# Constants first, rows in the columns' load, and a new order of steps in a Mamba-2 plus ternary-FFN layer

### What is the reference?

```python
x = x + layernorm(mamba2(layernorm(x)))        # in_proj, conv of 4 taps, silu, scan over time, gate, out_proj
x = x + layernorm(ffn(layernorm(x)))           # ternary W1, exact gelu, ternary W2
# mamba2, per core 2 sequences of 512 tokens, d_model 256, 8 heads of 64, state 128
z, xBC, dt = split(u @ in_proj_w.T)
xBC = silu(conv4(xBC) + conv_b)
dt  = softplus(dt + dt_bias);  A = -exp(A_log)
S_t = exp(dt_t * A) * S_(t-1) + (x_t * dt_t) B_t;   y_t = S_t C_t + D * x_t
y   = rmsnorm(y * silu(z)) * norm_w;   out = y @ out_proj_w.T
# ffn
w_t = clip(round(W / mean|W|), -1, 1)
out = gelu(x @ W1_t.T + b1) @ W2_t.T + b2
```

### Which lines change?

The three rows `dt_bias`, `A_log` and `D` are no longer loaded by a broadcasting transfer of their own; the host repeats them for the 128 partitions inside `cols`. The two small loads of `b2` move from ScalarE's queue to the end of SyncE's. The constants are set in another order: `ones` first, then `ident`, and the steps that need only one of them wait for it alone. "warm" multiplies `ones` by `ones` rather than `ident` by the triangles, six times rather than eight, and the two "keep" matmuls are gone. `ORDER` is a new list throughout.

```diff
-CONSTS = 15
+CONSTS = 13
-WARMS = 8
+WARMS = 6
 ORDER = [
-    ("add tap1", 11), ("warm", 0), ("ln1", 0), ("x state", 7), ("uT hi", 0), ("store", 1), ("warm", 1),
-    ("tap1", 10), ("u", 0), ("a log", 0), ("x state", 3), ("ln1", 1), ("ln1 pow", 0), ("ln1 pow", 1),
-    ("w hi", 0), ("warm", 2), ("warm", 3), ("warm", 4), ("scale state", 7), ("uT hi", 1), ("uT lo", 0),
-    ("u", 1), ("uT lo", 1), ("store", 0), ("w hi", 1), ("w hi", 2), ("w lo", 0), ("w lo", 1), ("uT", 0),
-    ("ln1", 2), ("ln1", 3), ("warm", 5), ("warm", 6), ("tap0", 0), ("wdt lo", 0), ("u", 2), ("tap1", 11),
-    ("taps", 0), ("uT", 1), ("u", 3), ("uT lo", 2), ("conv in", 0), ("wdt hi", 0), ("store", 2),
...
+    ("warm", 0), ("warm", 1), ("warm", 2), ("warm", 3), ("a log", 0), ("ln1", 0), ("warm", 4), ("ln1", 1),
+    ("ln1 pow", 0), ("warm", 5), ("u", 0), ("ln1 pow", 1), ("uT", 0), ("u", 1), ("uT hi", 0), ("w hi", 0),
+    ("uT lo", 0), ("w hi", 1), ("w lo", 0), ("uT", 1), ("conv in", 0), ("uT hi", 1), ("conv in", 1), ("wdt hi", 0),
+    ("w hi", 2), ("uT lo", 1), ("conv in", 2), ("w lo", 1), ("ln1", 2), ("conv in", 3), ("conv in", 4), ("tap0", 0),
...
 ]
...
         @block.gpsimd
         def _(pool):
+            nc.gpsimd.memset(ones[:], 1.0).then_inc(ones_set, 1)
             nc.gpsimd.memset(ident[:], 0.0).then_inc(consts, 1)
             nc.gpsimd.memset(mhalf[:], -0.5).then_inc(consts, 1)
+            pool.wait_ge(consts, 2)
+            nc.gpsimd.affine_select(out=ident[:], in_=ident[:], compare_op=ALU.not_equal, fill=1.0,
+                                    base=0, pattern=[[-1, P]], channel_multiplier=1).then_inc(ident_set, 1)
...
             def ln1_pow(n):
-                pool.wait_ge(consts, CONSTS)
+                pool.wait_ge(consts, 2)
                 rstd(ln1_ve, ln1_rstd, ve1, rs1, n)
...
         @block.scalar
         def _(act):
             act.dma_start(colp[:], cols).then_inc(w_ld["cols"], 16)
-            act.dma_start(rowp[:], rows.partition_broadcast(P)).then_inc(w_ld["rows"], 16)
-            for row in (0, 32):
-                act.dma_start(b2f[row:row + 1], b2).then_inc(w_ld["b2"], 16)
...
             def wdt_high(_):
                 act.wait_ge(w_ld["wdt"], 16)
-                act.wait_ge(consts, CONSTS)
+                act.wait_ge(consts, 3)
...
             def a_log(_):
                 use(EXP_LN)
-                act.wait_ge(w_ld["rows"], 16)
+                act.wait_ge(w_ld["cols"], 16)
...
             def uT(n):
                 if n == 0:
-                    pe.wait_ge(consts, CONSTS)
+                    pe.wait_ge(ident_set, 1)
...
             def warm(n):
 
-                pe.wait_ge(consts, CONSTS)
+                pe.wait_ge(ones_set, 1)
                 after_last_user(pe, pE_users, ("warm", n))
-                nc.tensor.matmul(pE[:, 0:2 * P], ident[:], tri[:].rearrange("p a t -> p (a t)"), start=True, stop=True).then_inc(warm_ps, 1)
-
-            def keep(n):
-
-                pe.wait_ge(consts, CONSTS)
-                pe.wait_ge(taps_done, CONV_BANK.index(BANKS) + 1)
-                nc.tensor.matmul(pY[:, 0:2 * P], ident[:], tri[:].rearrange("p a t -> p (a t)"), start=True, stop=True)
...
+                wide = ones[:].unsqueeze(1).to_broadcast([P, 2, P])
+                nc.tensor.matmul(pE[:, 0:2 * P].rearrange("p (a t) -> p a t", a=2), ones[:], wide,
+                                 start=True, stop=True).then_inc(warm_ps, 1)
```

More of the change, by code:

```diff
@@ L31 @@
 SP_STEPS = 15
-WARMS = 8
+WARMS = 6
 ORDER = [
[7 rows of a table removed]
[L45 to L103, removed]
-    ("hidden hi", 0), ("hidden hi", 1), ("ffn stats", 2), ("ln2 pow", 0), ("up", 8), ("hidden hi v", 12),
-    ("gate square", 6), ("gate hi", 6), ("mask G", 6), ("hidden lo v", 12), ("gelu", 2), ("gelu", 3), ("up", 9),
[3 rows of a table removed]
-    ("gate pow", 2), ("hidden lo v", 15), ("skip", 6), ("attn pow", 1), ("hidden hi", 4), ("hidden hi", 5),
-    ("mask G", 7), ("add inter", 6), ("gate square", 7), ("residual", 0), ("gelu", 6), ("gelu", 7), ("down", 8),
-    ("down", 9), ("skip", 7), ("hidden lo", 0), ("hidden hi", 6), ("u2T", 3), ("hidden hi", 7), ("ln2 pow", 1),
-    ("hidden lo", 2), ("add inter", 7), ("u2", 2), ("u2T hi", 2), ("gelu", 8), ("attn pow", 2), ("ffn pow", 0),
-    ("hidden hi", 8), ("gelu", 9), ("residual", 1), ("hidden lo", 4), ("ln2 pow", 2), ("ffn stats", 3),
-    ("gelu", 10), ("hidden hi", 9), ("hidden hi", 10), ("u2", 3), ("down", 10), ("down", 11), ("gelu", 11),
-    ("hidden hi", 11), ("u2T hi", 3), ("up", 12), ("up", 13), ("gelu", 12), ("gelu", 13), ("up", 14),
-    ("up", 15), ("gate pow", 3), ("hidden lo", 6), ("attn pow", 3), ("ffn out", 3), ("ffn pow", 1),
-    ("hidden lo", 8), ("down", 12), ("down", 13), ("residual", 2), ("gelu", 14), ("ln2 pow", 3),
-    ("residual", 3), ("hidden lo", 10), ("down", 14), ("down", 15), ("gelu", 15), ("ffn pow", 2),
-    ("ffn pow", 3),
@@ new lines @@
+    ("warm", 0), ("warm", 1), ("warm", 2), ("warm", 3), ("a log", 0), ("ln1", 0), ("warm", 4), ("ln1", 1),
[9 rows of a table added]
+    ("add tap1", 2), ("softplus exp", 0), ("conv in", 9), ("wout lo", 0), ("silu", 0), ("silu", 1), ("softplus", 2),
+    ("conv in", 10), ("softplus", 3), ("tap0", 6), ("softplus", 4), ("z silu", 0), ("add tap1", 3), ("softplus", 5),
+    ("softplus", 6), ("softplus", 7), ("z", 1), ("tap0", 7), ("softplus", 8), ("softplus", 9), ("softplus", 10),
+    ("silu", 2), ("softplus", 11), ("softplus", 12), ("silu", 3), ("softplus", 13), ("conv in", 11), ("softplus", 14),
@@ new lines @@
+    ("z silu", 1), ("step decay", 0), ("dt floor", 0), ("w1", 0), ("sums", 0), ("z", 2), ("log dt", 0),
+    ("sum exps", 0), ("log dt rows", 0), ("add tap1", 4), ("xT", 0), ("z silu", 2), ("head sums", 0), ("x token", 0),
+    ("add tap1", 5), ("z", 3), ("tap1", 6), ("dt decay", 0), ("split sums", 0), ("silu", 4), ("tap1", 7),
+    ("diff rhs", 0), ("xT", 1), ("taps", 3), ("z silu", 3), ("head sums", 1), ("silu", 5), ("diff rhs", 1), ("z", 4),
+    ("diff lhs", 0), ("x state", 0), ("diff", 0), ("split sums", 1), ("add tap1", 6), ("conv in", 12), ("decay", 0),
@@ new lines @@
+    ("tap0", 8), ("tap1", 8), ("diff", 1), ("B and G", 0), ("decay", 1), ("B G copy", 0), ("diff", 2), ("x token", 1),
+    ("mask G", 0), ("B and G", 1), ("decay", 2), ("diff rhs", 2), ("mix", 0), ("tap0", 9), ("state", 0), ("tap1", 9),
+    ("conv in", 13), ("B G copy", 1), ("new state", 0), ("x state", 1), ("abs sum", 1), ("taps", 4), ("add tap1", 7),
+    ("diff", 3), ("inter", 1), ("decay", 3), ("chunk decay", 0), ("diff lhs", 1), ("skip", 0), ("abs sums", 1),
+    ("diff", 4), ("diff lhs", 2), ("inter decay", 1), ("intra", 0), ("diff rhs", 3), ("decay", 4), ("scale state", 1),
@@ new lines @@
+    ("tap0", 10), ("w2", 0), ("add tap1", 8), ("diff", 5), ("xT", 2), ("decay", 5), ("B and G", 2), ("mask G", 1),
+    ("x token", 2), ("diff", 6), ("B G copy", 2), ("conv in", 14), ("decay", 6), ("mask G", 2), ("add tap1", 9),
+    ("xT", 3), ("skip", 1), ("y", 0), ("z silu", 4), ("state", 1), ("silu", 6), ("silu", 7), ("z", 5),
+    ("new state", 1), ("x state", 2), ("tap0", 11), ("mix", 1), ("add inter", 1), ("diff", 7), ("z silu", 5),
+    ("gate", 0), ("inter", 2), ("x token", 3), ("diff rhs", 4), ("mix", 2), ("gateT", 0), ("skip", 2), ("intra", 1),
@@ new lines @@
+    ("inter decay", 2), ("decay", 7), ("scale state", 2), ("diff rhs", 5), ("gate square", 0), ("diff", 8), ("y", 1),
+    ("z", 6), ("decay", 8), ("gate", 1), ("gate hi", 0), ("taps", 5), ("B and G", 3), ("intra", 2), ("z silu", 6),
+    ("silu", 8), ("z", 7), ("B G copy", 3), ("silu", 9), ("mask G", 3), ("gate square", 1), ("add inter", 2),
+    ("state", 2), ("gate lo", 0), ("silu", 10), ("silu", 11), ("gate mean", 0), ("gateT", 1), ("new state", 2),
+    ("z silu", 7), ("B and G", 4), ("gate hi", 1), ("y", 2), ("project", 0), ("B G copy", 4), ("mix", 3),
@@ new lines @@
+    ("mask G", 4), ("gate pow", 0), ("diff", 9), ("gate", 2), ("inter", 3), ("decay", 9), ("gate lo", 1),
+    ("gate square", 2), ("skip", 3), ("mix", 4), ("project", 1), ("inter decay", 3), ("diff", 10), ("add inter", 3),
+    ("attn out", 0), ("xT", 4), ("decay", 10), ("intra", 3), ("x token", 4), ("attn stats", 0), ("x state", 4),
+    ("B and G", 5), ("y", 3), ("xT", 5), ("attn pow", 0), ("gate", 3), ("state", 4), ("x token", 5), ("x1", 0),
+    ("skip", 4), ("B G copy", 5), ("gateT", 2), ("new state", 4), ("x state", 5), ("B and G", 6), ("gate hi", 2),
@@ new lines @@
+    ("intra", 4), ("B G copy", 6), ("gate lo", 2), ("gate square", 3), ("mask G", 5), ("diff rhs", 6), ("inter", 5),
+    ("y", 4), ("gate", 4), ("xT", 6), ("skip", 5), ("scale state", 5), ("diff", 11), ("inter decay", 5),
+    ("project", 2), ("decay", 11), ("diff rhs", 7), ("diff lhs", 3), ("mix", 5), ("add inter", 5), ("x token", 6),
+    ("diff", 12), ("gateT", 3), ("decay", 12), ("B and G", 7), ("gate square", 4), ("diff", 13), ("gate mean", 1),
```

(57 more changed lines are left out.)

13 lines of the change are left out of this document (6 added, 7 removed), and 10 rows, old and new, of the table ORDER.

### Where does the old version spend its time?

How to read it: one execution, slowest core, us unless ns; L and a number is a source line. 1 busy time by engine, 2 the same in 40 slices (tenths; PEclk the granted TensorE clock), 3 DMA queues, 4 the chain that set the end, 5 groups by cost and what they waited for, 6 DMA issues and landing times.

```text
span 155.6 us, 3005 instructions; the slowest of 8 cores (145.1 to 155.6 us)
## 1 busy us (share of the span) xinstructions
PE 139.8 (90%) x957; PEld 116.2 (75%) x957; DVE 118.4 (76%) x256; ACT 106.8 (69%) x201; POOL 96.0 (62%) x129
## 2 busy tenths in 40 slices
...
DMA packets 3555, 6.27 MB, mean 40 GB/s; under 512 B 722, under 2 KB 2772, under 8 KB 3284
## 3 DMA queue, kind: packets, MB, share of 16 engines
...
HBM read 5.03 MB, written 1.05 MB: 39 GB/s over the span
## 4 chain that ended last, share of the span: by engine, by line
PE 70%; issue 10%; ACT 7%; POOL 5%; DVE 4%; DVEq 1%; POOLq 1%; ACTq 0%
PE pZ L1407 8%; PE pZ L1305 8%; PE pT L1233 7%; PE pC L1270 6%; PE pY L1381 6%; PE pC L1458 6%; PE pC L1429 5%; PE pG L1369 4%; PE pE L1390 3%; PE pE L1338 3%; PE pE L1469 3%; PE pC L1288 3%; ACT L1029 2%; ACT sz L1095 2%; PE pE L1251 1%
## 5 line engine op out<-in xcount | busy, mean ns | idle before, releaser
L1212 ACT ACTIVATE w_f<-pC,colp 128x256 f32<-128x256 f32 x32 | 13.2, 473 | 10.2 <-PE pC L1429 10.0
L1429 PE MATMUL pC<-wz_hi,w_t 128*128 128x256 f32 x64 | 18.4, 318 | 0.1
L757 DVE SCALAR_TENSOR_TENSOR acc<-pC,colp,acc 128x510 f32<-128x510 f32 (+2 forms) x24 | 16.5, 740 | 1.5 <-ACT acc L1074 0.9
L1429 PE MATMUL pC<-wz_lo,w_t 128*128 128x256 f32 x64 | 17.4, 304 | 0.0
L1458 PE MATMUL pC<-w_t,uTh 128*128 128x256 f32 x56 | 16.0, 315 | 0.0
L1458 PE MATMUL pC<-w_t,uTl 128*128 128x256 f32 x56 | 15.5, 305 | 0.0
L1429 PEld LDWEIGHTS pC<-wz_hi,w_t 128*128 128x128 f32 x64 | 14.0, 219 | 0.8 <-DVE wz_lo L960 0.3
L1429 PEld LDWEIGHTS pC<-wz_lo,w_t 128*128 128x128 f32 x64 | 14.1, 220 | 0.3 <-issue 0.3
L1029 ACT ACT_TABLE_LOAD x10 | 12.8, 1283 | 0.2
L546 POOL TENSOR_TENSOR rsf<-vef,mhalf 128x2 f32<-128x2 f32 x4 | 2.8, 691 | 16.3 <-DVE vef L723 16.3
L603 POOL TENSOR_TENSOR acc<-acc,xbc 128x511 f32<-128x511 f32 x10 | 12.6, 1275 | 0.0
...
## 6 DMA issues: line engine op xcount, KB each, us to landing
...
b2f<-b ACTq DMA_DIRECT2D x2, 1.0 KB
colp<-cols ACTq DMA_DIRECT2D x1, 26.5 KB, 2.9
```

Source lines behind the costliest of these rows:

```text
L757: nc.vector.scalar_tensor_tensor(acc[q % RING][:, tap:L], conv_bank(q)[:, 0:L - tap], colp[:, w:w + 1], acc[q % RING][:, tap:L], ALU.mult, ...
L1212: nc.scalar.activation(hf[q % 2][:, c, :], pF[q % 2][:, c * HALF:(c + 1) * HALF], ACT.Gelu, bias=colp[:, m:m + 1]).then_inc(gelu_ready, 1)
L1429: last = nc.tensor.matmul(pF[q % 2][:, c2 * HALF:(c2 + 1) * HALF], w1_t[:, c, m * P:(m + 1) * P], part[n % 2][:, c, :], start=(c, k) == (0 ...
```

### How fast was the old version?

| | before |
|---|---|
| time, median of 3 runs | 157.42 us (157.36 to 157.95) |
| span of the profiled execution, its slowest core | 155.6 us |
| spans of cores 0 to 5 | 155.3 to 155.6 us, granted TensorE clock 0.826 to 0.827 |
| spans of cores 6 and 7 | 145.9 and 145.1 us, granted clock 0.990 and 0.986 |
| TensorE busy | 139.8 us (90%), 957 matmuls |
| VectorE busy | 118.4 us (76%) |
| ScalarE busy | 106.8 us (69%), 10 table loads of 1283 ns at one line |
| GpSimd busy | 96.0 us (62%) |
| HBM read | 5.03 MB, all in the first 20 us |
| loads of `cols`, `rows`, `b2` (ScalarE's queue) | 26.5, 12.0 and 1.0 KB |

### Faster or slower?

Change in run time: +1.9%.

The changed kernel took 160.85 us (median of 4 runs, 160.33 to 164.71) against 157.5 us before; ratio 1.0188 with a 95% interval from 1.0153 to 1.0223. The kernel is slower, and the time lies outside the predicted range. In some runs neighbouring cores have a lower granted clock than the others and the time is longer (here the run of 164.71 us, cores 6 and 7 at 0.82), so variants are best compared by their runs without it.

What follows compares the result with a forecast made beforehand. TensorE was taken to set the pace from its first convolution matmul to about 149 us. 157.4 less 1.0 (start), 0.4 (warming step) and 0.3 (idle time) made 155.7, moved to 156.2 us for new gaps; range 153.9 to 158.6.

Steps and rivals of the forecast that it cites:

- The start: Up to the first convolution matmul at 12.42 us: starting TensorE's dense stretch sooner gains 0.5 to 1.5 us, say 1.0.
- a dropped warming step: Inside TensorE's dense stretch: one warming step goes, gaining about 0.4 us; the other dropped filling steps only filled idle time.
- the second load of x: Before the second transposition: landed at 8.27 us and was claimed to stay there, limiting how much sooner convolution starts.
- the two terms together: The sooner start of the first convolution matmul, 1.0 us, and the warming step taken out, 0.4 us.
- The new order: Inside TensorE's dense stretch: may close part of 1.2 us of idle time between 30 and 40 us, 0.3 us net.
- gaps that it may open: VectorE and ScalarE are almost full between 30 and 40 us; for new gaps the forecast moved from 155.7 to 156.2 us.
- The way to the other side: TensorE idles about 3 us between the two transpositions, falls to slow level, loses 2 us; with new gaps about 158.3 us.
- The tail: The last 7 us of the kernel, after TensorE's dense stretch: its steps keep their order.

### Why was the prediction wrong?

The forecast was 156.2 us (153.9 to 158.6), 1.2 us faster than the median of 157.4 us; the kernel took 160.85 against 157.5 us.

The main cause of the measured outcome is the new sequence of the steps behind the start. With the changed kernel's start, constants and loads but the old sequence from the first convolution step on, the kernel took 147.3 us; with the new sequence it took 160.85. That is 13.5 us lost to the sequence, and it outweighs the 10 us that everything else in the change gained (157.3 to 147.3 us). The two cancel but for 3.4 us. Of the 10 us some 9 are a higher granted clock and about 1 is work that starts sooner.

**The start was to gain 0.5 to 1.5 us, say 1.0, and a dropped warming step 0.4.** The first convolution matmul came 2.3 us sooner, at 10.10 us rather than 12.42, so the mechanism was right and the matmul's time too small. The mis-sized part is the second load of x, which was said to stay where it was, landing at 8.27 us. Its statistics began at 5.87 us in the changed kernel. The loads alone do not do this. With them changed alone VectorE waited for that load on no core, where before it waited on five of eight, by 0.47 to 1.48 us; but the statistics stood behind the first half's normalisation and began at 6.76 to 8.21 us by core (before 7.25 to 8.27), and the first convolution matmul began at 11.9 to 12.7 us as before. Core 6 with the loads changed alone:

```profile
7.60 0.74 DVE L716 BATCH_NORM_STATS2 st<-X 128x6 f32<-128x256 f32 x2
```

What brings the gain is the load together with VectorE's new order, which takes the second half's statistics ahead of that normalisation. And the 2.3 us did not all become time: among cores with a clock of 0.98 or more, the new start with the old sequence took 1.1 us less than the kernel before (medians 144.3 and 145.4 us), where 1.4 us was forecast for the two terms together.

**The new order was to close 0.3 us of idle time net, with 0.5 us set aside for gaps that it may open.** This is the step that failed: the new order behind the start cost 13.5 us in place of a net loss of 0.2. The forecast named the nearly full VectorE and ScalarE as a risk, but worked out no gap from the new list: it took the list for nearly neutral and compared only TensorE's own sequence. What a list changes is when each of the other engines reaches what TensorE waits for. Cutting the list at two places showed the loss in all three parts: the slowest span rose from 145.2 us with the old sequence behind the new start to 149.5 with the new sequence from the first output projection on (about 80 us), to 155.5 from the first matmul of the scan's decays on (about 45 us), and to 158.5 with it everywhere. The last 3 us go with two steps: with the sum of |W1| on ScalarE and the fourth normalisation on VectorE moved back, TensorE's idle time between 20 and 30 us fell from 4.8 to 2.2 us, the half clock behind the gap went, and the slowest span fell to 155.4 us.

For the middle, the longest of TensorE's waits between 40 and 120 us in the changed kernel (what waited, what ended it: us in all, times, longest):

```profile
PE pE L1329 <- POOL drhs L620: 2.8, 1, 2.8
PE pG L1316 <- POOL lnd L603: 1.8, 1, 1.8
PE pY L1372 <- DVE R L873: 1.4, 1, 1.4
PE pT L1223 <- DVE thr L833: 1.4, 1, 1.4
```

and the longest in the kernel with the new start and the old sequence, 36 to 108 us:

```profile
PE pZ L1300 <- ACT sz L1090: 1.0, 2, 0.6
PE pY L1377 <- DVE wz_f L895: 0.7, 1, 0.7
PE pT L1228 <- DVE wx_lo L900: 0.6, 1, 0.6
```

Under the new list TensorE stands before single late products of GpSimd and VectorE. GpSimd in turn idles 8.2 us before its masks of G (the product of C and B) for ScalarE's copy, against 3.6 us under the old one, and what stands behind the masks is late. VectorE also has more to do for the same work. Its groups in the changed kernel (busy us, mean ns of one):

```profile
L873 DVE SCALAR_TENSOR_TENSOR R<-R,bg 128x1024 f32<-128x1024 f32 x8 | 14.2, 1770 | 1.6 <-POOL bg L648 1.6
L727 DVE TENSOR_SCALAR u<-X,mv,rs 128x256 f32<-128x256 f32 x8 | 5.6, 736 | 0.3 <-POOL rs L539 0.3
L903 DVE TENSOR_TENSOR S<-S,etot 128x512 f32<-128x512 f32 x4 | 5.3, 1324 | 0.0
```

and with the old sequence:

```profile
L878 DVE SCALAR_TENSOR_TENSOR R<-R,bg 128x1024 f32<-128x1024 f32 x8 | 10.9, 1364 | 0.0
L732 DVE TENSOR_SCALAR u<-X,mv,rs 128x256 f32<-128x256 f32 x8 | 3.1, 428 | 0.9 <-POOL rs L544 0.9
L908 DVE TENSOR_TENSOR S<-S,etot 128x512 f32<-128x512 f32 x4 | 3.0, 756 | 0.0
```

The three groups take 25.1 us in place of 17.0, and the groups that write R and S are longer on all eight cores. None of their operands lies in the accumulator banks, and the one that the runs isolate stretched where GpSimd worked beside it: the two subtractions of one normalisation took 3.36 us across GpSimd's subtraction of 2.39 us, and 0.99 us when moved beside GpSimd's short operations of some 0.47 us. The Trainium skill, in "SBUF — State Buffer", section "SBUF: two separate sides", says that VectorE and GpSimd share one pair of ports, which whichever starts first holds for its whole instruction while the other waits fully, if VectorE's operation is in a mode that uses both ports, or has two inputs in SBUF and GpSimd's operation reads SBUF. The trace agrees as far as the 3.36 us against 0.99 go; in which mode the subtractions ran, no run shows.

Stretching alone is not the loss. With the new sequence from the first projection on the three groups took 20.1 us, with it from the decays on 22.2: they grew by 3.1, 2.1 and 2.9 us where the span grew by 4.3, 6.0 and 3.0. What else makes up the loss in the middle stays open. Giving GpSimd alone its old sequence, in the kernel that has the new one from the decays on, made it take 180 us in place of 157.3, with GpSimd idle for 15.6 us before the masks in place of 7.0: the four engines' sequences no longer fitted, so this does not tell how much of the loss lies with GpSimd.

**The way to the other side: TensorE falls back to the slow level between the two transpositions and loses 2 us.** It did fall back: on core 0 the granted clock was 0.66 from 10 to 12 us and 0.74 from 12 to 16 us, after pauses of 1.07 us before the first transposition and 1.40 us between the two, not 3 us as forecast. It cost little. In the kernel with the new start and the old sequence six of eight cores had it (0.50 to 0.62 of the clock from 10 to 12 us) and took 143.8 to 145.2 us, and the two without it took 143.5 and 144.7 us. The 158.3 us named for this way is near the time, but for another reason. The fall behind the new gap, 0.50 of the clock from 25 to 30 us, went with the gap when the two steps were moved, and both together cost 3 us.

**What the prediction left out: the other clock.** It used durations from core 1 at a granted clock of 0.81 for the whole span and took that clock for given. The page of before had the counter-evidence: cores 6 and 7 did the same work at 0.99 of the clock in 145.9 and 145.1 us. Some ten of the 157 us hung on a lower clock that ended with the new start: one run of the kernel before that had a clock of 0.985 or more on every core took 147.61 us. Neither the loads alone (157.3 us, the low clock in all six runs) nor the warming (the old one put back whole on the new start: 147.4 us) accounts for it; which edit of the start does stays open. 0.81 is neither of TensorE's two levels, 1.2 and 2.4 GHz. The Trainium skill, in "TensorE: Matmul & The Clock Gate", section "Seeing it yourself", tells of a limit on peak current that takes a whole die to 13/16 of the clock (0.8125) once three of its cores run dense matmuls. The rows agree on the figure, 0.81. They disagree on the whole die: in the kernel before, cores 4 and 5 had 0.827 while 6 and 7 of the same die had 0.99. By the rule the dense kernel of 147.3 us should be held at 13/16 too and take, as an estimate from the kernel before, about 157 us; in none of its four runs was any core (clocks of 0.962 to 0.992).

**The tail.** That the last 7 us nearly keep their length was right: from the start of the last matmul to the end it was 6.5 us in the changed kernel and 7.0 us before.
